# Mixture-of-experts rows gathered into two staging halves and copied into xg by ScalarE

### What is the reference?

```python
h = x @ W.T + lora(x)                      # 4096 rows of 512, adapters chosen per batch entry
scores = softmax(h @ gate_w.T)             # 64 experts
topk_w, topk_idx = top_k(scores, 6)        # normalised to sum 1
# rows of each expert are collected in a buffer of C rows
g = einsum('ecd,efd->ecf', buf, w_gate)    # F = 352
u = einsum('ecd,efd->ecf', buf, w_up)
eo = einsum('ecf,edf->ecd', silu(g) * u, w_down)
y = zeros.at[st].add(eo[se, pos_c] * sw)   # back to the rows they came from
out = x + y + shared_swiglu(h)
```

### Which lines change?

A tile's rows are gathered into one half of a new buffer `xs`; ScalarE copies that half into `xg` after it has made `xgh` of the tile before. The gather of tile t waits for the copy of tile t - 2 instead of for the transposes, and in GpSimd's loop it stands one tile further ahead. TensorE waits for the copy (`xg_ready`) where it waited for the DMA. In `down` the two waits are parted: `hm` still ahead of the third chunk, `xgl` ahead of that chunk's last matmul.

```diff
-                    def pick(t, par):
+                    def gather(t, par, fresh=False):
                         col = field(pool, t, T_COL, 0, NCOL * NCOL - 1) & (NCOL - 1)
+                        if not fresh:
+
+                            pool.wait_ge(xg_ready, t - 2)
                         pool.tensor_copy(idxc[par][:], idxT[:, bass.ds(col, 1)]).then_inc(idx_ready, 1)
-
-                    def gather(t, par):
-
                         pool.wait_ge(idx_ready, t + 1)
-                        pool.wait_ge(tx_done, t)
                         hold(pool, "pool")
-                        pool.indirect_dma_start(out=xg[:], out_offset=None, in_=H_d,
+                        pool.indirect_dma_start(out=xs[:, par * D:(par + 1) * D], out_offset=None, in_=H_d,
                                                 in_offset=bass.IndirectOffsetOnAxis(ap=idxc[par][:], axis=0)
-                                                ).then_inc(xg_loaded, 16)
-                        pick(t + 1, 1 - par)
+                                                ).then_inc(xs_loaded[par], 16)
...
-                            gather(2 * i + par + 3, 1 - par)
+                            gather(2 * i + par + 4, par)
                             add_rows(i, par)
...
+                    def rows(t):
+
+                        act.wait_ge(xs_loaded[1], ((t + 1) >> 1) * 16)
+                        if not (isinstance(t, int) and t == 1):
+                            act.wait_ge(xs_loaded[0], (t >> 1) * 16)
+                        act.copy(xg[:], xs[:, bass.ds((t & 1) * D, D)]).then_inc(xg_ready, 1)
...
                             rows_hi(g + 1)
+                            rows(g + 2)
...
-                    def down(g, par, after):
+                    def down(g, par, last_tile=False):
                         for n, (f0, fw) in enumerate(FC):
-                            if n == 2:
-                                after()
                             o = par * WROW + DN0 + n * D
-                            last = split_mm(o_ps[:], hh[0:fw, f0:f0 + P], hl[0:fw, f0:f0 + P],
-                                            wh[0:fw, o:o + D], wl[0:fw, o:o + D], n == 0, n == len(FC) - 1)
+                            if n == 2 and not last_tile:
+
+                                pe.wait_ge(hm_ready, g + 2)
+                            nc.tensor.matmul(o_ps[:], hh[0:fw, f0:f0 + P], wh[0:fw, o:o + D], start=n == 0, stop=False)
+                            nc.tensor.matmul(o_ps[:], hh[0:fw, f0:f0 + P], wl[0:fw, o:o + D], start=False, stop=False)
+                            if n == 2 and not last_tile:
+
+                                pe.wait_ge(xgl_ready, g + 3)
+                            last = nc.tensor.matmul(o_ps[:], hl[0:fw, f0:f0 + P], wh[0:fw, o:o + D], start=False,
+                                                    stop=n == len(FC) - 1)
...
                             if k == 3:
-                                pe.wait_ge(xg_loaded, (g + 2) * 16)
+                                pe.wait_ge(xg_ready, g + 1)
```

More of the change, by code:

```diff
@@ L95, in moe_kernel @@
         idx_ready, xg_loaded = sem("idx_ready"), sem("xg_loaded")
+        xs_loaded = [sem(f"xs_loaded{p}") for p in range(2)]
         def load_expert(sp, e, par, parts=range(NLD)):
@@ L855, in moe_kernel @@
             eo = sb(ctx, "eo", [P, 2 * D])
+            xs = sb(ctx, "xs", [P, 2 * D])
             g_ps, u_ps, xt_ps, ht_ps, o_ps = (ps(ctx, n) for n in ("g_ps", "u_ps", "xt_ps", "ht_ps", "o_ps"))
-            tx_done = sem("tx_done")
+            tx_done, xg_ready = sem("tx_done"), sem("xg_ready")
             xgh_ready, xgl_ready, gu_done, silu_done = sem("xgh_ready"), sem("xgl_ready"), sem("gu_done"), sem("silu_done")
@@ L923, in add_rows @@
                                                 compute_op=ALU.add).then_inc(added[par], 16)
-                    pick(1, 1)
-                    for t in range(1, 3):
-                        gather(t, t % 2)
+                    pool.wait_ge(xg_loaded, 16)
+                    for t in range(1, 4):
+                        gather(t, t % 2, t < 3)
                     pool.wait_ge(y_stored, 16 * (TOK // P))
@@ L937, in _ @@
                         pool.wait_ge(added[par], (pairs + 2) * 16)
+                        pool.wait_ge(xs_loaded[par], (pairs + 1 + par) * 16)
                     hold(pool, "pool")
@@ L946, in rows_hi @@
                         act.copy(xgh[:], xt_ps[:]).then_inc(xgh_ready, 1)
+                    def rows(t):
[3 more added lines that the diff above has]
+                        act.copy(xg[:], xs[:, bass.ds((t & 1) * D, D)]).then_inc(xg_ready, 1)
                     rows_hi(0)
+                    rows(1)
                     def split_weights(g, word, fresh):
@@ L1046, in transpose_rows @@
                         last.then_inc(tx_done, 1)
-                    def wait_turned(g):
-                        pe.wait_ge(hm_ready, g + 1)
-                        pe.wait_ge(xgl_ready, g + 2)
-                    def down(g, par, after):
+                    def down(g, par, last_tile=False):
                         for n, (f0, fw) in enumerate(FC):
-                            if n == 2:
-                                after()
                             o = par * WROW + DN0 + n * D
-                            last = split_mm(o_ps[:], hh[0:fw, f0:f0 + P], hl[0:fw, f0:f0 + P],
-                                            wh[0:fw, o:o + D], wl[0:fw, o:o + D], n == 0, n == len(FC) - 1)
+                            if n == 2 and not last_tile:
[6 more added lines that the diff above has]
+                                                    stop=n == len(FC) - 1)
                         last.then_inc(d_done, 1)
@@ L1086, in expert @@
                         if first:
-                            wait_turned(g0)
+                            pe.wait_ge(hm_ready, g0 + 1)
+                            pe.wait_ge(xgl_ready, g0 + 2)
                         else:
-                            down(g0 - 1, 1 - par, lambda: wait_turned(g0))
+                            down(g0 - 1, 1 - par)
                         transpose_h(g0)
@@ L1094, in expert @@
                                 transpose_rows(g + 1)
-                                down(g - 1, par, lambda: wait_turned(g))
+                                down(g - 1, par)
                                 transpose_h(g)
@@ L1107, in _ @@
                     pe.wait_ge(hl_ready, last + 1)
-                    down(last, 1, lambda: None)
+                    down(last, 1, True)
 def kernel(x, itok_B_0_6, L0_cond_W, L0_cond_A, L0_cond_Bm, L0_cond_scalings, L0_ffn_gate_w, L0_ffn_w_gate, L0_ffn_w_up,
```

### What does the profiler show before the change?

One profiled execution on the slowest core, in us unless ns is written; L12 is line 12 of the kernel. 1 busy time (PEld: TensorE's weight loads), 2 busy tenths in 40 slices (PEclk: granted clock), 3 DMA queues, 4 the chain that ended last, 5 costly groups with the idle time before them and its releaser, 6 DMA issues.

```text
span 2414.2 us, 49421 instructions
## 1 busy us (share of the span) xinstructions
PE 2213.6 (92%) x11667; PEld 1870.8 (77%) x11668; DVE 1219.0 (50%) x2321; ACT 812.2 (34%) x1701; POOL 967.9 (40%) x1151
## 2 busy tenths in 40 slices
PE   6999999999899999989998999899989989989897
PEld 5887777777688877777877887778777777777786
DVE  6787433223454555545555455455555554545454
ACT  3343121112233333333333333333333333333332
POOL 5777740000234444434434443344434433434334
PEclk8999999999899999999999999999999999999998
DMA  6343112212555555555555455555565565555543
GB/s 231 117 131 123 54 53 74 82 52 81 177 137 142 140 143 143 145 165 140 143 150 164 109 143 157 158 139 141 142 172 143 150 168 138 141 137 140 169 102 69
DMA packets 122550, 320.00 MB, mean 133 GB/s; under 512 B 20513, under 2 KB 29473, under 8 KB 121314
## 3 DMA queue, kind: packets, MB, share of 16 engines
q0 software_dynamic: 57568, 122.92, 25.6%
q1 hardware_dynamic: 64962, 196.82, 22.7%
HBM read 234.54 MB, written 85.66 MB: 133 GB/s over the span
## 4 chain that ended last, share of the span: by engine, by line
PE 52%; DMA 18%; issue 3%; POOLq 1%; POOL 0%; DVE 0%; ACT 0%; DVEq 0%
DMA xg<-H_rows,idxc 18%; PE o_ps L105 6%; PE g_ps L105 6%; PE o_ps L106 5%; PE o_ps L107 5%; PE u_ps L106 5%; PE g_ps L106 5%; PE g_ps L107 5%; PE u_ps L105 5%; PE u_ps L107 5%; PE xt_ps L1045 4%; PE ht_ps L1076 2%; POOLq L863 1%; DMA out_dram<-eo,idxd 0%; POOL out_dram L921 0%
## 5 line engine op out<-in xcount | busy, mean ns | idle before, releaser
L921 POOL DMA_INDIRECT out_dram<-eo,idxd x224 | 409.6, 1829 | 472.1 <-DVE eo L1000 394.7
L105 PE MATMUL g_ps<-wh,xgh 128*128 128x352 f32 x892 | 325.2, 365 | 137.5 <-DMA xg<-H_rows,idxc 128.5
L904 POOL DMA_INDIRECT xg<-H_rows,idxc x224 | 223.5, 998 | 493.9 <-PE xt_ps L1045 246.9
L1000 DVE TENSOR_SCALAR eo<-o_ps,wT 128x512 f32 (+1 forms) x223 | 167.4, 751 | 411.3 <-DMA out_dram<-eo,idxd 212.0
L1006 DVE TENSOR_TENSOR wl<-w_raw,wh x512 | 366.1, 725 | 3.8 <-ACT wh L961 3.7
L1011 DVE TENSOR_TENSOR hm<-gs,u_ps 128x352 f32<-128x352 f32 x223 | 116.2, 521 | 436.1 <-ACT gs L965 436.1
L105 PE MATMUL o_ps<-wh,hh 128*128 128x512 f32 (+1 forms) x669 | 308.4, 461 | 20.0 <-DVE hl L1023 1.7
L961 ACT CAST wh<-w_raw x512 | 302.7, 644 | 37.4 <-issue 30.3
L105 PEld LDWEIGHTS g_ps<-wh,xgh 128*128 128x128 f32 x892 | 168.9, 189 | 176.3 <-DMA xg<-H_rows,idxc 146.7
L965 ACT ACTIVATE gs<-g_ps 128x352 f32<-128x352 f32 x223 | 103.6, 465 | 585.3 <-PE u_ps L107 585.3
L107 PE MATMUL u_ps<-wh,xgl 128*128 128x352 f32 x892 | 291.0, 326 | 0.0
(11 more groups left out here) (204 smaller groups left out, 3801.4 us busy)
## 6 DMA issues: line engine op xcount, KB each, us to landing
w_raw<-wE_dram SPq DMA_DIRECT2D x256, 544.0 KB, 6.5
xraw<-xT_dram SPq DMA_DIRECT2D x16, 512.0 KB
H_rows<-H_s SPq DMA_DIRECT2D x16, 512.0 KB
H_cols<-HT_s SPq DMA_DIRECT2D x16, 512.0 KB
wt_raw<-H_cols SPq DMA_DIRECT2D x8, 1024.0 KB
xraw<-xn_dram SPq DMA_DIRECT2D x32, 256.0 KB, 2.7
out_dram<-xraw SPq DMA_DIRECT2D x32, 256.0 KB
xg<-H_rows,idxc POOLq DMA_INDIRECT x225, 3.4
```

The lines of the kernel that those rows point to most:

```text
L105: nc.tensor.matmul(out_, lh, rh, start=first, stop=False)
L904: pool.indirect_dma_start(out=xg[:], out_offset=None, in_=H_d, in_offset=bass.IndirectOffsetOnAxis(ap=idxc[par][:], axis=0)).then_inc(xg_l ...
L921: pool.indirect_dma_start(out=out, out_offset=bass.IndirectOffsetOnAxis(ap=idxd[par][:], axis=0), in_=eo[:, par * D:(par + 1) * D], in_off ...
L1000: dve.tensor_scalar(eo[:, bass.ds((g & 1) * D, D)], o_ps[:], wT[:, bass.ds(col, 1)], None, ALU.mult).then_inc(eo_ready, 1)
```

### How fast was the old version?

| what | value |
|---|---|
| time, median of 3 runs | 2413.12 us |
| profiled execution: time / span | 2416.37 us / 2414.2 us |
| TensorE matmul busy | 2213.6 us, 92% of the span |
| VectorE / ScalarE / GpSimd busy | 1219.0 / 812.2 / 967.9 us |
| granted TensorE clock, mean | 0.973 |
| ScalarE idle before the `hh` copy (L970), until the transposes of h | 493.8 us over 223 tiles |
| one 128 x 512 copy of ScalarE (L946) in the timeline | 0.59 us |
| chain that ended last: TensorE / DMA into `xg` | 52% / 18% |

### Faster or slower?

The kernel now needs 7.0% less time.

The changed kernel takes 2243.24 us, the median of four runs (2236.83 to 2244.59), against 2411.47 us for the kernel before in the runs beside it: a ratio of 0.9305, with a 95% interval from 0.9269 to 0.9340. The profiled execution took 2244.59 us, with a span of 2242.4 us and a mean granted TensorE clock of 0.988 (before: 2414.2 us and 0.973).

What follows compares the result with a forecast made beforehand. The prediction took TensorE to bound some 220 row tiles, each repeating every 7.1 us with nothing late. It summed 2413 - 110 - 57 = 2246 us, with a few microseconds returning, so 2252 us, range 2215 to 2305.

Steps and rivals of the forecast that it cites:

- my step that 8 us between a gather and ScalarE's copy are room enough: Gather sent right behind the scatter, its ScalarE copy in the next tile: 8 us of room, where it was about 5.
- the way I gave for the time to end on the other side: Late gather blocks ScalarE's copy, hh, hl and TensorE's third chunk: 0.9 us per tile, about 2444 us; slower: 0.04.
- weight loads only as slowing scatters: At the start and behind scatters that weight loads slow, a few microseconds of the gain return.
- The first term: TensorE's waits for xg at gate and up's fourth chunk: two staging halves gain 110 of 128.5 us.
- The second term: Third chunk of down: with the xgl wait two matmuls later, xgl is there in time, gaining 57 us.
- 0.27 us for some 210 tiles: Third chunk of down: the gain per tile from the later xgl wait, 57 us in all.
- The 0.62 us copy fits into ScalarE's idle time: ScalarE's idle time before each hh copy, about 2.2 us, absorbs 0.6 us of copying and some lateness.
- The scatters did come to wait more for earlier ones: Scatters, now close before the gathers, land later; named within the slower case of about 2444 us.

### Why the time fell by 7%, and where the forecast was off

**The total was right: 2252 us forecast, 2243.24 measured, inside 2215 to 2305. Its two terms were not: one was too small, the other too large by about as much, and that they cancelled is luck.** I had put 110 us on the staging and 57 us on the parted waits in down. The runs put all of it on the staging. With the staging alone, `xgl` waited for beside `hm` as before, the kernel took 2241.00 us against 2418.48 for the kernel before (177 us, a ratio of 0.9267). With the staging and the parted waits it took 2243.24 us against 2411.47 (168 us, a ratio of 0.9305); the intervals of the two ratios overlap.

**The main cause is the lead of the gathers over the landing of their rows.** Before, a gather could leave only when xg had been transposed, and TensorE stood 62 times, 128.5 us in all, until it had landed. After the change TensorE waits for no gather once the tiles run, although the landing still takes up to 8.0 us (8.9 before). With the gather issued one tile later and everything else kept, the kernel took 2616.65 us, and ScalarE waited 176 times for the rows. So my step that 8 us between a gather and ScalarE's copy are room enough held: the gather at 1403.69 us is read by the copy at 1411.13. And the way I gave for the time to end on the other side, a late gather blocking ScalarE's copy, then hh, then hl, then TensorE's third chunk, is what happens as soon as the lead is gone.

**Why gathers were late: the weight loads.** With each weight load cut to an eighth of its columns (the products then use old weights) the kernel before took 2269.12 us in one run, the longest landing was 4.8 us instead of 8.9, and the wait for xg was gone but for 0.2 us. The forecast had named weight loads only as slowing scatters; its sum did not need the reason.

**The first term was too small, 110 for 177 us, because a stall costs more than its wait.** I took a discount from the 128.5 us, where an addition was due. In the kernel before, 72 tiles over 8 us held 179 us above the usual 7.1 each; with the staging alone one tile is over 8 us. Part of that is not waiting: TensorE's clock falls behind some of the stalls. These are three tiles in a row of the kernel before (stretch, its length, busy time of PE, PEld, DVE, ACT and POOL, granted clock, DMA share, GB/s):

```profile
1544.83:1552.19 7.36, 7.24 (x42) 6.14 (x41) 4.39 (x8) 3.30 (x7) 3.92 (x5) 1.00 0.39 71
1552.19:1562.66 10.47, 7.27 (x42) 6.13 (x41) 3.89 (x7) 2.76 (x7) 4.31 (x5) 0.99 0.94 287
1562.66:1570.99 8.33, 8.33 (x42) 7.49 (x41) 3.88 (x7) 2.78 (x7) 3.23 (x4) 0.80 0.12 32
```

The middle one meets a weight load (DMA share 0.94), and TensorE stands 3.1 us in it. The one behind it waits for nothing, TensorE is busy throughout, and it takes 8.33 us at a granted clock of 0.80, a mix of the two levels of 1.2 and 2.4 GHz: 1.2 us more than the usual 7.1. The same view of all tiles, of the kernel before and of the one with the staging alone:

```profile
640.00:2390.00 1750.00, 1598.09 (x8822) 1381.36 (x8821) 899.30 (x1608) 643.55 (x1389) 708.89 (x883) 0.98 0.54 144
640.00:2215.00 1575.00, 1564.26 (x8811) 1355.23 (x8811) 890.64 (x1609) 760.24 (x1610) 734.35 (x880) 1.00 0.61 160
```

Before, 0.02 of 1750 us is 35 us of clock, with the staging alone none. Taken as lost time, which is an estimate and an upper bound where TensorE also stood, that and the 128.5 us of waiting make some 163 of the 177 us; the rest is not assigned. The Trainium skill, page "TensorE: Matmul & The Clock Gate", section "Part 1: The HAM clock gate", says that the throttled level is the default and that activity releases it. The trace agrees: the clock was 1.00 in the tile before the stall, 0.80 in the one behind it, and with TensorE busy all through that tile it was 1.00 again in the next.

**The second term was wrong on top of the staging: 57 us forecast, none measured.** The step that failed is "0.27 us for some 210 tiles". The wait ahead of the third chunk of down did go, and short tiles came down from about 7.04 to 6.85 us. But I had looked at TensorE alone and had not asked which chain comes next. It is VectorE's: xgl, two reads of the tile table into registers, eo, hl, and TensorE waits for hl at the third chunk of gate and up. That wait of the weight loads rose from 15.3 us with the staging alone to 70.3 us with both parts, and the tiles longer than 7.25 us from 55 to 103. In most of the long tiles eo starts 1.55 to 1.9 us after down's last matmul, in a short one 1.1 to 1.3 us; before the change it was 1.1 us in most tiles. With the two reads moved ahead of hm the wait for hl was gone and eo came 1.1 to 1.2 us after down in every tile, which puts the delay on the reads. That kernel still took 2263.87 us: the reads now delayed hm in 68 tiles by 2.0 us each, and TensorE stood 45.3 us for hm. With the xgl wait also put back it took 2328.84 us. So the parted waits are worth 65 us with the reads there and nothing with the reads behind xgl, and neither place of the reads beat 2241 us. Without the staging the parted waits brought 26 us (2392.22 against 2418.48 us), the tiles that stood for xg giving nothing.

**Why the same two reads are over in time in some tiles and not in others** can be read from the trace of the kernel after, which also holds the loads of table words into registers (line 866). First a long tile, in which down's last matmul starts at 1383.25, then the short tile shown above (loads: how many, min/median/max ns, first and last start):

```profile
L866 DVEq TENSOR_LOAD <-tab x1: 1016/1016/1016, 1382.3 to 1382.3; - x1
1382.67 1.01 POOL L906 DMA_INDIRECT xs<-H_rows,idxc  x1 [0.85 <-POOL idxc L903]
1385.08 0.75 DVE L1012 TENSOR_SCALAR eo<-o_ps,wT 128x512 f32 x1 [2.19 <-DMA out_dram<-eo,idxd]
...
L866 DVEq TENSOR_LOAD <-tab x2: 302/303/304, 1404.6 to 1405.4; - x2
```

In 73 of the 213 tiles from 690 us on, eo comes 1.55 us or more after down's last matmul. In 72 of these one of VectorE's two loads took 0.75 us or more instead of 0.3, and 71 of those loads overlap GpSimd's issue of a gather; in the other 140 tiles no load took that long. **What stays open** is whether the issue of the gather makes the load slow: nothing was run that moved it against the reads. Long tiles also go together with longer issue times of the scatter, 2.4 to 3.1 us where short tiles mostly have 1.8. With both parts and the reads moved ahead of hm every scatter took 1.6 to 1.9 us, so the earlier gathers and the parted waits are not enough to lengthen it; what does is not shown.

**Two smaller points held.** The 0.62 us copy fits into ScalarE's idle time: it still idles 256 us before hh. The scatters did come to wait more for earlier ones, 77.5 instead of 48.8 us on GpSimd, but this does not hold eo: where the trace tells the landing of the scatter whose half of eo is written anew (108 tiles), it lies 2.3 us or more ahead of eo.

### What carries over to other kernels?

When a buffer's refill waits for its reader, compare the longest landing with the room and not the median, and give the refill a whole step of lead; staging without that lead can be worse than none. Price a stall of TensorE by the tile that stands and the one behind it, since the clock may be down behind the stall. Before counting a wait that is taken from one chain, find the chain that ends next: a gain of 0.25 us per tile lasts only if nothing else is within 0.25 us.

### What was not expected of the hardware?

One load of a table word into VectorE's registers took 0.30 us at the least and 1.1 us at the most in the kernel after. Where the two reads with their arithmetic are all that stands ahead of hm, VectorE idles 137.7 us over 68 tiles, 2.0 us each, and its busy time shows nothing of it. GpSimd's issue of the scatter of 128 rows took 1.57 to 3.08 us in the kernel after. The span of its 128 x 1 copy of indices ahead of a gather is 0.78 us at the median, where it was 0.20 us in the kernel before; but it begins some 0.6 us before the scatter ahead of it ends and is over 0.2 us behind that end, so this is no slower copy.
